# The query and key projection of a two-layer transformer: query rows regrouped over both tiles, the two query tiles handled together, the norm one batch further ahead

### Which function is being tuned?

```python
h = _layernorm(x) * (1 + ca) + sa          # ca, sa, ga: one value per batch and channel
x = x + ga * attn(h, Wq, Wk, Wv, Wo)       # layer 0: 32 heads of 8, 8 KV heads; layer 1: 16 heads of 16, 4 KV heads
...
def attn(h):                               # then a feed-forward block; in layer 1 a mixture of experts
    Q, K, V = h @ Wq.T, h @ Wk.T, h @ Wv.T # split into heads
    Q, K = rope(Q), rope(K)                # x * cos + rotate_half(x) * sin
    # layer 1 only: window of 32 keys, and
    q = q / norm(q) * qk_temp;  k = k / norm(k)
    return softmax(Q @ K.T) @ V @ Wo.T
```

### Which lines change?

Query rows are ordered by dimension first, then head, over both tiles: tile 0 holds the first half of every head's dimensions, tile 1 the second. So the partner in the rotation sits in the other tile on the same partition. DVE multiplies each full tile by cos and by sin, tile 0 as soon as its own products are there, and then adds or subtracts across tiles. All other steps of q (square, unit length, the splits into parts, the remainders) take both tiles in one instruction. In layer 1 one spread over rows serves both query tiles. The norm has two buffers, and its mean, centring, square and variance are made two batches ahead. Six part pairs are ordered into three runs; layer 0 stores and layer 1 loads one run at a time, with the query part repeated by a broadcast source. Bytes stay as they were.

```diff
-PAIRS6 = [(0, 0), (0, 1), (1, 0), (1, 1), (0, 2), (2, 0)]
+PAIRS6 = [(0, 0), (0, 1), (0, 2), (1, 0), (1, 1), (2, 0)]
+RUNS = [(0, 3), (3, 5), (5, 6)]
...
-        norm = Norm(k, pre + "ln", sb, ps, L.n, SA, CA)
+        norm = Norm(k, pre + "ln", sb, ps, L.n, SA, CA, RING)     # RING = 2
...
 # SP, layer 0: 12 + 6 stores a batch before
+                    for part, (lo, hi) in enumerate(RUNS):
...
+                        for t in range(DT):
+                            one = src[:, part, t, :].rearrange("p (o n) -> p o n", o=1).broadcast_to([P, hi - lo, S])
+                            sp.dma_start(to[t, :, lo:hi, :], one).then_inc(done, 16)
...
 # PE
+                def product_q(b, u):
+                    pe.wait_ge(norm.s_h, b + 1)
+                    wait(pe, s_xread, 2 * b - 1)
+                    for t in range(DT):
+                        for c in range(DT):
+                            mm = pe.matmul(ps_x[0][:, t, :], wq[:, c, t * P:(t + 1) * P], h[:, u, c, :],
+                                           start=(c == 0), stop=(c == DT - 1))
+                        mm.then_inc(s_x if t else s_first, 1)
...
+                def one(b, u, _):
+                    if exists(b):
+                        product_q(b, u)
+                    if exists(b + 2):
+                        norm.pe_mean(pe, b + 2, u)
+                    if unit and exists(b - 1):
+                        over_rows(b - 1, 0)
+                    if exists(b + 1):
+                        norm.pe_spread(pe, b + 1, 1 - u)
+                    if exists(b - 1):
+                        turn_v(b - 1)
+                        if unit:
+                            head_sums(b - 1, 1)
+                    if exists(b):
+                        product_kv(b, u)
+                        if unit:
+                            head_sums(b, 0)
+                    if unit and exists(b - 1):
+                        over_rows(b - 1, 1)
+                    if exists(b + 2):
+                        norm.pe_var(pe, b + 2, u)
...
 # DVE
+                def turn_q(b, u):
+                    n = 2 * b
+                    dve.wait_ge(s_first, b + 1)
+                    wait(dve, s_rest, n - 3)
+                    for t in range(DT):
+                        if t:
+                            dve.wait_ge(s_x, n + 1)
+                        dve.tensor_tensor(rot[u][0][:, t, :], ps_x[0][:, t, :], cos[0][:, :], ALU.mult)
+                        last = dve.tensor_tensor(rot_sin[0][:, t, :], ps_x[0][:, t, :], sin[0][:, :], ALU.mult)
+                    last.then_inc(s_xread, 1)
+
+                def add_q(b, u):
+                    dve.wait_ge(s_xread, 2 * b + 1)
+                    dve.tensor_tensor(rot[u][0][:, 0, :], rot[u][0][:, 0, :], rot_sin[0][:, 1, :], ALU.subtract)
+                    dve.tensor_tensor(rot[u][0][:, 1, :], rot[u][0][:, 1, :], rot_sin[0][:, 0, :],
+                                      ALU.add).then_inc(s_rot, 1)
...
+                def one(b, u, _):
+                    if exists(b + 1):
+                        norm.dve_invert(dve, b + 1)
+                    if exists(b):
+                        turn_q(b, u)
+                    if exists(b + 2):
+                        norm.dve_centre(dve, b + 2, u)
+                    if exists(b):
+                        add_q(b, u)
+                    if unit and exists(b - 1):
+                        to_unit(b - 1, 1 - u, 0)
+                    if exists(b + 1):
+                        norm.dve_scale(dve, b + 1, 1 - u)
...
 # load_operands, layer 1: 12 loads a batch before
+    for part, (lo, hi) in enumerate(RUNS):
+        rows = slice(lo * L.HD, hi * L.HD)
+        src = qs[ds(b, 1), part, :, :, :].rearrange("o d h n -> o d (h n)")
+        sp.dma_start(qx[rows, :, :].rearrange("d h n -> d (h n)"),
+                     src.broadcast_to([hi - lo, L.HD, L.H * S])).then_inc(sem, 16)
+        sp.dma_start(kx[rows, :, :].rearrange("d g n -> d (g n)"),
+                     ks[ds(b, 1), 0:hi - lo, :, :, :].rearrange("o p d g n -> (o p d) (g n)")).then_inc(sem, 16)
...
-        order = np.arange(D).reshape(DT, L.G // DT, L.R, L.HD).transpose(0, 3, 1, 2).ravel()
+        order = np.arange(D).reshape(L.H, L.HD).T.ravel()
```

More of the change, by code:

```diff
@@ L300, in phase_project @@
         TABLES = 7 if unit else 4
[L301 to L307, removed]
+        QSTORES, KSTORES = (1, 1) if unit else (5, 3)
+        shape = [[P, DT, S], [KV, S]]
+        rot = [[sb(pre + f"rot_{x}{u}", shape[t]) for t, x in enumerate("qk")] for u in range(2)]
+        rot_sin = [sb(pre + f"rot_sin_{x}", shape[t]) for t, x in enumerate("qk")]
+        rest = [sb(pre + f"rest_{x}", shape[t]) for t, x in enumerate("qk")]
+        parts = [[sb(pre + f"parts_{x}{u}", [shape[t][0], PARTS] + shape[t][1:], BF16) for t, x in enumerate("qk")]
+                 for u in range(2)]
         vT = sb(pre + "vT", [P, S])
         vpad = [sb(pre + f"vpad{u}", [P, L.G, QT, VW]) for u in range(2)]
-        ps_x = [ps(pre + f"ps_x{t}", [P, S]) for t in range(ROT)]
+        ps_x = [ps(pre + "ps_q", [P, DT, S]), ps(pre + "ps_kv", [P, S])]
         ps_v = ps(pre + "ps_v", [P, QT, 2 * KV])
         s_w, s_tables = k.sem(pre + "weights_in"), k.sem(pre + "tables_in")
-        s_x, s_xread = k.sem(pre + "product"), k.sem(pre + "product_read")
+        s_x, s_xread, s_first = k.sem(pre + "product"), k.sem(pre + "product_read"), k.sem(pre + "first_tile")
         s_rot, s_p1, s_rest, s_p2, s_p3 = (k.sem(pre + n) for n in ("rot", "part1", "rest", "part2", "part3"))
-        s_out = [k.sem(pre + f"parts_out{m}") for m in range(SLOTS6)]
+        s_out = [[k.sem(pre + f"{x}_out{u}") for x in "qk"] for u in range(2)]
         s_vT, s_vtr, s_vpad, s_ones = (k.sem(pre + n) for n in ("vT", "v_turned", "vpad", "ones"))
@@ L319, in phase_project @@
         if unit:
[L320 to L327, removed]
@@ L342, in rounds @@
-        def rounds(eng, run, drain=True):
+            HEADS = [L.H, L.G]
+            ROWS_T = [P, KV]
+            head_of = [sb(pre + f"head_of_{x}", [P, L.H if x == "q" else P // L.HD]) for x in "qk"]
+            temp = sb(pre + "temp", [P, 1])
+            sq = [sb(pre + f"sq_{x}", shape[t]) for t, x in enumerate("qk")]
+            length = [sb(pre + f"len_{x}", [P, QT * HEADS[t]]) for t, x in enumerate("qk")]
+            inv = [sb(pre + f"inv_{x}", [P, QT * HEADS[t]]) for t, x in enumerate("qk")]
@@ new lines, in phase_project, with exists @@
+            inv_rows = [sb(pre + f"inv_rows_{x}", [P, QT * ROWS_T[t]]) for t, x in enumerate("qk")]
+            ps_n = [ps(pre + f"ps_n_{x}", [P, S]) for x in "qk"]
+            s_sq, s_sum, s_len, s_inv, s_wide, s_over, s_unit = (k.sem(pre + n) for n in (
+                "sq", "sum", "len", "inv", "inv_rows", "over_rows", "unit"))
+        norm = Norm(k, pre + "ln", sb, ps, L.n, SA, CA, RING)
+        s_final = s_unit if unit else s_rot
+        def exists(b):
+            return not isinstance(b, int) or 0 <= b < B
@@ L343, in rounds @@
+        def rounds(eng, run, after=1):
             for u in range(2):
-                run(u, u)
+                run(u, u, u)
             with eng.Fori(1, B // 2 - 1) as i:
                 for u in range(2):
-                    run(2 * i + u, u)
+                    run(2 * i + u, u, 2 * i + u)
             for u in range(2):
[L349 to L354, removed]
+                run(B - 2 + u, u, B - 2 + u)
+            for e in range(after):
+                run(B + e, e % 2, B + e)
@@ L367, in _ @@
                     sp.dma_start(temp[:, :], ins["temp"]).then_inc(s_tables, 16)
[L369 to L389, removed]
@@ L391, in one, with store_q @@
-                def one(b, u):
-                    for t in range(ROT):
-                        store(b, u, t)
+                def store_q(b, u):
+                    sp.wait_ge(s_p3, 2 * b + 1)
+                    src, done = parts[u][0], s_out[u][0]
+                    if unit:
+                        sp.dma_start(qs[ds(b, 1), :, :, :, :].rearrange("o p (t d) h n -> (o d h) (p t) n", t=DT),
+                                     src[:, :, :, :].rearrange("r p t n -> r (p t) n")).then_inc(done, 16)
+                        return
+                    to = qs[ds(b, 1), :, :, :].rearrange("o (r t d) h n -> t (o d h) r n", t=DT, d=L.HD // DT)
+                    for part, (lo, hi) in enumerate(RUNS):
+                        if hi - lo == 1:
+                            sp.dma_start(qs[ds(b, 1), lo * L.HD:hi * L.HD, :, :].rearrange("o (t d) h n -> (o d h) t n", t=DT),
+                                         src[:, part, :, :]).then_inc(done, 16)
+                            continue
+                        for t in range(DT):
+                            one = src[:, part, t, :].rearrange("p (o n) -> p o n", o=1).broadcast_to([P, hi - lo, S])
+                            sp.dma_start(to[t, :, lo:hi, :], one).then_inc(done, 16)
@@ new lines, in store_k @@
+                def store_k(b, u):
```

(311 more changed lines are left out.)

61 lines of the change are left out of this document (26 added, 35 removed).

### What did one profiled run look like?

The page is one execution under the profiler, slowest core; times in us unless marked ns, Lnnn a source line. Parts: engine busy times, 40 slices in busy tenths (PEclk is TensorE's granted clock), DMA queues, the critical chain, the costliest instruction groups (busy, mean ns, idle before and its releaser), DMA issues. The chain is left out here.

```text
span 3011.9 us, 51244 instructions
## 1 busy us (share of the span) xinstructions
PE 2394.3 (79%) x16627; PEld 1602.8 (53%) x16656; DVE 1561.2 (52%) x1977; ACT 1273.8 (42%) x2309; POOL 778.2 (26%) x1029
## 2 busy tenths in 40 slices
PE   6758888888887699998847545479699699999971
PEld 4421222222223377775635434357577599999971
DVE  2548888888884433326737601043243355555544
ACT  1326888888883244333410034312344343443420
POOL 1330000000000222222320000000372266656646
PEclk9778999999999799998868767796699799999985
DMA  3441111111112100001258576623020222222214
GB/s 136 116 144 44 58 59 59 59 59 59 59 59 88 43 1 0 0 20 34 60 95 106 66 107 109 108 95 147 31 77 35 84 74 72 76 76 73 73 54 146
DMA packets 150650, 215.47 MB, mean 72 GB/s; under 512 B 27592, under 2 KB 108520, under 8 KB 145896
## 3 DMA queue, kind: packets, MB, share of 16 engines
q1 hardware_dynamic: 144384, 197.01, 25.6%
q0 software_dynamic: 6144, 16.79, 1.8%
HBM read 123.40 MB, written 89.52 MB: 71 GB/s over the span
## 5 line engine op out<-in xcount | busy, mean ns | idle before, releaser
L1158 DVE TENSOR_REDUCE att_top<-att_ps_m 128x2 f32<-128x1024 f32 x512 | 602.9, 1220 | 110.6 <-PE att_ps_m L997 110.6
L1132 ACT ACTIVATE att_prob<-att_ps_s 128x512 f32<-128x512 f32 x1024 | 528.6, 603 | 106.7 <-PE att_ps_s L1013 106.6
L1013 PE MATMUL att_ps_s<-att_qx,att_kx 51*128 51x512 bf16 x1024 | 293.1, 381 | 79.7 <-ACT att_prob L1132 79.6
L2166 POOL TENSOR_TENSOR exp_hid_low<-exp_hid,exp_hid_high 128x256 fp32r<-128x256 f32 x320 | 242.6, 778 | 208.1 <-DVE exp_hid_high L2203 208.1
L1024 PE MATMUL att_ps_o<-att_prob,att_v 128*32 128x512 f32 x2048 | 273.6, 606 | 0.1
L2203 DVE CAST exp_hid_high<-exp_hid 128x256 fp32r<-128x256 f32 x320 | 189.9, 610 | 96.5 <-ACT exp_hid L2136 95.4
L997 PE MATMUL att_ps_m<-att_kx,att_qx 48*128 48x512 bf16 x1024 | 201.1, 389 | 24.1 <-DMA att_v<-v_rows 17.1
L1013 PEld LDWEIGHTS att_ps_s<-att_qx,att_kx 51*128 51x128 bf16 x1024 | 78.7, 94 | 244.7 <-ACT att_prob L1132 210.8
L125 PE MATMUL exp_ps_h<-exp_x_low,exp_w_high 128*128 128x256 f32 x640 | 183.1, 286 | 0.0
L126 PE MATMUL exp_ps_h<-exp_x_high,exp_w_low 128*128 128x256 f32 x640 | 183.0, 286 | 0.0
L127 PE MATMUL exp_ps_h<-exp_x_high,exp_w_high 128*128 128x256 f32 x640 | 182.9, 286 | 0.0
(11 more groups left out here) (276 smaller groups left out, 5359.3 us busy)
## 6 DMA issues: line engine op xcount, KB each, us to landing
o_rows<-att_o SPq DMA_DIRECT2D x96, 256.0 KB, 2.1
q_parts<-prj_parts SPq DMA_DIRECT2D x144, 128.0 KB, 1.9
exp_w<-in_exp_w SPq DMA_DIRECT2D x16, 1024.0 KB
att_qx<-q_parts SPq DMA_DIRECT2D x128, 96.0 KB
max_qx<-q_parts SPq DMA_DIRECT2D x48, 256.0 KB
att_qx<-q_parts SPq DMA_DIRECT2D x48, 256.0 KB
expert_rows<-row_zero SPq DMA_DIRECT2D x42, 256.0 KB, 3.1
exp_rows<-expert_rows SPq DMA_DIRECT2D x42, 256.0 KB
```

The source lines that it names most:

```text
L1013: pe.matmul(ps_s[bank(kt, i)][:, :], kx[u][lo:lo + ROWS_S, kt * P:(kt + 1) * P], qx[u][lo:lo + ROWS_S, jj, :], start=True, stop=True).then ...
L1132: act.activation(prob[:, kt % 2, HEADS[h], :], ps_s[bank(kt, h)][:, :], ACT.Exp, scale=SCALE).then_inc(s_prob, 1)
L1158: dve.tensor_reduce(top[w][:, :, m:m + 1], ps_m[m % RING][:, :, :], AX.X, ALU.max).then_inc(s_top, 1)
L2166: pool.tensor_tensor(hid2[v][1][:, f, :], hid[f % KEEP][:, :], hid2[v][0][:, f, :].bitcast(FP32), ALU.subtract).then_inc(s_hid_low, 1)
```

### How long did it take before?

| | |
|---|---|
| time, median of 3 (range) | 3014.72 us (3005.55 to 3018.57) |
| profiled execution: its time / its span | 3013.69 / 3011.9 us |
| mean granted TensorE clock | 0.888 |
| busy: PE / DVE / ACT / POOL | 2394.3 / 1561.2 / 1273.8 / 778.2 us |
| layer 0 projection, 125 to 150 us: busy PE / DVE / ACT / POOL | 15.60 / 14.30 / 9.34 / 8.98 of 25 us, clock 0.79, DMA share 0.45 |
| layer 1 projection, 1425 to 1450 us: the same | 21.35 / 17.48 / 11.39 / 6.79 of 25 us, clock 0.86, DMA share 0.26 |
| rotation's final additions: first, last start | 59.3 us (layer 0), 1515.6 us (layer 1) |
| layer 1 row maxima, 1650 to 1675 us: PE / DVE | 19.13 / 19.60 of 25 us, clock 0.86, DMA share 0.83 |

### Did it help?

Change in run time: +4.1%.

The changed kernel takes 3135.78 us (median of 4, 3129.83 to 3145.05) against 3014.98 us, a ratio of 1.0408 with a 95% interval of 1.0371 to 1.0446: slower by about 120 us.

A forecast was written before the change was run, and what follows sets the result against it. The prediction took layer 0 rounds as bound by the norm chain and layer 1 projection as near PE's limit. It summed 52 + 16 - 8 = 60 us less, to 2955 us, with a range of 2915 to 2995.

The forecast's parts named there:

- The norm is the chain of a layer 0 round: Layer 0 projection: two norm buffers cut a round from 21.24 to 14.5 us, 52 us less over eight rounds.
- Layer 1 gains 2 us a round, 16 us: Layer 1 projection: one spread instead of two saves 1 us a round, fewer waits for h perhaps another, in eight rounds.
- The second norm ahead of the first round and the draining round give 8 us back: Both projections pay for a second norm before the first round, layer 1 for one more draining round: about 8 us.
- The broadcast loads of layer 1 change nothing: Layer 1 reloading of parts: bytes and row lengths stay the same, so about no change in time.
- the way to the other side: Layer 1 row maxima and attention: broadcast loads a fifth slower over some 400 us cost 80 us, about 3035 us total.
- the estimate of 60 us less: Whole kernel: 52 us from layer 0 plus 16 from layer 1 minus 8 given back, 60 us less.

The follow-up runs named there:

- the two runs with well shaped large q loads: Changed kernel with dimensions outermost and copies inside for q and k, 2897.45 us; changed kernel with q loads reading different rows, none repeated, 2889.17 us; before 3009.10.
- the run without copies: Changed kernel with each q load of a run reading 48, 32 or 16 different rows, so layer 1 scores are wrong: 2889.17 us against 3009.10.

### Why was the prediction wrong?

The main cause of the slower time is one detail of the loads by which layer 1 reads back the parts of q: a load took its two or three copies of a part as the outermost dimension of the source. Only about as many DMA engines as there are copies then worked on it (share 0.18 of 16 engines, three packets in flight, 52 GB/s), and the row maxima and the attention of layer 1, which wait for these loads, took 285.3 and 418.8 us instead of 186.8 and 313.4. That is 203.9 us lost, against 83.5 us gained in the two projections. With the 16 dimensions outermost and the copies inside, for q and k alike, at the same count and sizes of loads, both phases fell to 177.1 and 287.9 us and the kernel took 2897.45 us against 3009.10; with these loads alone added to the old kernel it took 3217.74.

The Trainium skill has this in "DMA: Bandwidth & Descriptors", Rules for kernel authors: "a leading zero-stride broadcast of c copies — confines the whole DMA to at most c engines". The traces agree: share 0.18 with three copies leading, 1.04 with 16 dimensions leading.

Point by point:

- **The norm is the chain of a layer 0 round, and a second buffer takes a third of the round out (52 us less).** Right in mechanism, near in size partly by luck. The phase ended 60.0 us earlier. I took one round of 21.24 us for all, where the mean was 20.06, and 14.5 us for the new one, where it is 11.74; the two errors partly cancelled. (Eight times the 6.74 us between them is 54 us; I had rounded down to 52.) Over seven rounds PE's waits for h and for the squares of the norm fell from 21.6 + 17.8 to 5.1 us, and its idle time from 39.5 to 7.1 us, 4.6 us a round: that is the chain. The other 3.7 us of the 8.3 a round were no part of the prediction: PE's own work, which it took as fixed, fell from 100.92/7 = 14.4 to 75.12/7 = 10.7 us a round, while the granted clock read 0.91 instead of 0.78.
- **Layer 1 gains 2 us a round, 16 us, as PE is near its limit: one microsecond of PE's work and one of its waits.** Both were mis-sized. The phase became 23.5 us shorter, its rounds (1500.91 - 1359.80)/7 = 20.16 us before and (1412.76 - 1297.28)/7 = 16.50 after. Over the seven rounds PE's busy time fell from 125.44 to 111.92 us, 1.9 us a round, and its idle time from 15.67 to 3.56 us, 1.7 us a round, at clocks of 0.87 and 0.86. The size hangs on the clock: in the two runs with well shaped large q loads the same projection code had a clock of 0.80, its rounds averaged 17.9 us, and the phase was only 15.9 and 16.0 us shorter than before the change. Why the clock differed stays open.
- **The second norm ahead of the first round and the draining round give 8 us back.** Mostly not: about 4 us. The first layer 0 shift (the step that makes h) starts at 48.06 us instead of 48.43. From the last shift to the last store of layer 1 34.3 us pass instead of 29.9.
- **The broadcast loads of layer 1 change nothing, as bytes and row lengths stay.** This is the step that failed. I priced them by bytes, and a transfer's time here went by the number of engines that its shape lets work. Bytes did stay (197.00 MB on the queue of these loads after, 197.01 before), but the queue's busy share of the 16 engines fell from 25.6% to 20.2% over the span while the time rose: a falling share beside longer waits was the mark of it. I named a slower reload as the way to the other side, but at a fifth of some 400 us, 80 us, and gave a slower kernel 6%; it cost 203.9 us.

Without this step the estimate of 60 us less was still short of what the projections gave: with the q rows of each pair loaded alone again, and all else as in the changed kernel, it was 82 us faster than before the change (2927.43 against 3009.10).

### What carries over to other kernels?

When transfers are merged, look at the outermost dimension of source and destination before the bytes: a broadcast belongs inside the large dimension (16 here), not in front of it. The changed kernel itself holds the contrast: its layer 0 stores also repeat a part by broadcast, but inside 128 partitions, and between 100 and 125 us they ran at a share of 0.74 and 214 GB/s. In the profile, engines waiting for a DMA at a low, flat DMA share (0.18 here) meant here that few DMA engines worked, not that the transfers were light. And PE's busy time is not a fixed price when a change fills its idle time: in layer 0 it shrank by a quarter at a clock of 0.91 instead of 0.78. That the clock rises cannot be counted on: the same layer 1 code, with PE busy 97% of its rounds, had 0.86 and 0.87 in two of the kernels and 0.80 in two others.

### What did the runs show of the hardware that was not expected?

Well shaped large loads beat small ones of the same bytes. With three q loads a batch on all engines instead of six, row maxima and attention took 177.1 and 287.9 us against 185.3 and 313.9. A window of the first shows 188 GB/s at share 1.03; the small loads gave 102 GB/s at 0.83 over 25 us before the change. That is 188/(1.03 x 16) = 11 GB/s for each busy engine against 102/(0.83 x 16) = 8. The order of the k rows is not the reason: the run without copies has the k loads of the run with six small q loads, and its two phases took 174.8 and 282.9 us. The executions of the two kernels lie apart (2888.22 to 2906.12 us with large loads, 2916.96 to 2933.07 with small), but against the kernel before their intervals still touch (0.9584 to 0.9707, 0.9683 to 0.9806), and the layer 1 projection was 7.6 us slower in the first, so the size of the gain in the whole time is not settled.

Three engines alone moved 52 GB/s at share 0.18, so 52/(0.18 x 16) = 18 GB/s for each busy engine, where 16 give 11 each. Later in the batch, with two packets in flight and then one, it was 36/(0.09 x 16) = 25.

In the layer 1 projection after, a small DVE operation took as long as a POOL operation beside it (timeline of the kernel after):

```profile
1360.94 2.13 POOL L699 TENSOR_TENSOR prj_rest_q<-prj_rot_q,prj_parts_q 128x1024 f32<-128x1024 f32 x1 [6.52 <-ACT prj_parts_q L580]
1361.06 2.16 DVE L533 TENSOR_SCALAR prj_inv_rows_k<-prj_inv_k 128x256 f32<-128x256 f32 x1
```

The k form of it took 0.29 us in the kernel before. Its median is 2.16 us after, when the POOL operation takes both query tiles at once. The Trainium skill, "SBUF — State Buffer", section Who interferes with whom, describes an SBUF port pair shared by DVE and GpSimd, held for a whole instruction by the one that issues first, and counts tensor_scalar among the DVE operations that can take it. The start 0.12 us behind the POOL operation and the two ends, 1363.07 and 1363.22 us, agree with that, but no run here took the POOL operation away.
